# Other homes for three products, keys a slot later and gelus ahead of the third exponentials in a two-head attention kernel

### What is the reference?

```python
h = gelu(codebook[x] @ W1 + b1) @ W2 + b2              # x: 8 x 512 token ids, DIM 256, HID 1024
n = layernorm(h); tok, pos = n[..., :128], n[..., 128:]
q = rotate(pos @ Wq)                                   # 16 heads of 64
k, v = pos @ Wk, tok @ Wv                              # 4 key and value heads, 4 query heads to each
att = q k^T / 8 + slope * (i - j), causal
e = exp(att - max); att = e / (1 + sum(e))
h = h + (att v) @ Wo
n = layernorm(h)
h = h + gelu((n @ U1) @ V1 + b1f) @ U2 @ V2 + b2f      # rank 64, FF 1024
```

### What was edited?

Slots 6 and 7 of a batch are changed. The keys of the next batch's first four heads leave the end of slot 6 for the middle of slot 7. The last pair's queries (q, computed in slot 6) go to `c_bank` instead of `a_bank`, those keys also to `c_bank`, and the first half of d to `a_bank`. In the burst slot ScalarE loads the gelu table after the second exponentials, then takes u and the attention output, then the gelus, and only then the copy of the turned probabilities (`move`), the exponential table, the copy of g and the third exponentials. VectorE takes the low parts of k, u and d before `invert` and `normalize_first`, and only y after them. Every sum computed stays the same.

```diff
--- before.py
+++ after.py
@@ -574,14 +574,19 @@
 def middle(t):
 
     i, j = divmod(t, PAIRS)
-    return [({5: "y", 6: "u", 7: "d"}[j], i - 1, 0)] if 1 <= i < B and j in (5, 6, 7) else []
+    out = []
+    if j == PAIRS - 1 and i + 1 < B:
+        out.append(("k", (t + 1) // 2, 0))
+    if 1 <= i < B and j in (5, 6, 7):
+        out.append(({5: "y", 6: "u", 7: "d"}[j], i - 1, 0))
+    return out
 
 
 def late(t):
 
     i, j = divmod(t, PAIRS)
     out = []
-    if t % 2 == 0 and t // 2 + 1 < ALL // REP:
+    if t % 2 == 0 and j != PAIRS - 2 and t // 2 + 1 < ALL // REP:
         out.append(("k", t // 2 + 1, 0))
     if i + 1 < B and j == 3:
         out.append(("x", i + 1, 0))
@@ -679,9 +684,11 @@
 
         if (kind, n, m) in home:
             return home[kind, n, m]
-        if kind in "qx" or (kind, m) in (("y", 1), ("f", 2), ("f", 6)) or kind == "k" and n % 2 == 0:
-            return a_bank
-        return c_bank
+        if kind == "q":
+            return c_bank if n % PAIRS == 7 else a_bank
+        if kind == "k":
+            return a_bank if n == 0 or n % KVH == 2 else c_bank
+        return a_bank if kind == "x" or (kind, m) in (("y", 1), ("f", 2), ("f", 6), ("d", 0)) else c_bank
 
     before = {}
     for shared in (a_bank, c_bank):
@@ -891,19 +898,26 @@
                     high(*use)
                 if t < ALL_PAIRS:
                     exps(t, 1)
+                if burst(t):
+
+                    act.activation(spare[:, :], ident[:, 0:1], ACT.Gelu_apprx_tanh)
                 for use in middle(t):
                     high(*use)
                 if t >= 2:
                     o_part(t - 2)
-                if 1 <= t <= ALL_PAIRS:
+                if 1 <= t <= ALL_PAIRS and not burst(t):
                     move(2 * (t - 1))
-                if t < ALL_PAIRS:
+                if t < ALL_PAIRS and not burst(t):
                     exps(t, 2)
                 for use in late(t):
-                    high(*use)
-                    if use[0] == "f" and use[2] == KF - 1:
-
-                        act.activation(spare[:, :], ident[:, 0:1], ACT.Exp)
+                    if use[0] != "g":
+                        high(*use)
+                if burst(t):
+                    move(2 * (t - 1))
+
+                    act.activation(spare[:, :], ident[:, 0:1], ACT.Exp)
+                    high("g", t // PAIRS - 1, KF - 1)
+                    exps(t, 2)
 
             def y_part(half):
                 act.wait_ge(end_y_full, half + 1)
@@ -1042,7 +1056,8 @@
                     dve.wait_ge(c2_added, n + 1)
                     dve.wait_ge(d_full, 2 * n + m + 1)
                     two = h[:, n % 3, 2 * m:2 * m + 2, :]
-                    dve.tensor_tensor(two, c_bank.rearrange("p (t n) -> p t n", t=2), two, ALU.add).then_inc(d_added, 1)
+                    dve.tensor_tensor(two, bank_of(kind, n, m).rearrange("p (t n) -> p t n", t=2), two, ALU.add)\
+                        .then_inc(d_added, 1)
 
             def o_rest(p):
                 dve.wait_ge(o_high, p + 1)
@@ -1077,10 +1092,15 @@
                         low(*use)
                 if t < ALL_PAIRS:
                     minima(t, 2)
+                for use in middle(t):
+                    if use[0] != "y":
+                        low(*use)
+                if t < ALL_PAIRS:
                     invert(t, 1)
                     normalize_first(t)
                 for use in middle(t):
-                    low(*use)
+                    if use[0] == "y":
+                        low(*use)
                 if t >= 2:
                     o_rest(t - 2)
                 for use in late(t):
@@ -1343,7 +1363,7 @@
                     pe.wait_ge(z_low, n + 1)
                     for t in (2 * m, 2 * m + 1):
                         tok = slice(t * P, (t + 1) * P)
-                        mm = three(c_bank[:, (t % 2) * DIM:(t % 2 + 1) * DIM],
+                        mm = three(bank_of(kind, n, m)[:, (t % 2) * DIM:(t % 2 + 1) * DIM],
                                    [((z_hi[:, tok], z_lo[:, tok]), (g["v2_hi"][:, :], g["v2_lo"][:, :]))])
                     mm.then_inc(d_full, 1)
 
```

### What does the profiler show before the change?

How to read it: one execution, slowest core, us unless ns; L and a number is a source line. 1 busy time by engine, 2 the same in 40 slices (tenths; PEclk the granted TensorE clock), 3 DMA queues, 4 the chain that set the end, 5 groups by cost and what they waited for, 6 DMA issues and landing times.

```text
span 975.4 us, 17527 instructions
## 1 busy us (share of the span) xinstructions
PE 888.8 (91%) x6172; PEld 634.4 (65%) x6172; DVE 572.7 (59%) x1907; ACT 669.4 (69%) x1558; POOL 558.6 (57%) x471
## 2 busy tenths in 40 slices
PE   7999878889998998999989998999899998998897
PEld 6888755557754675467646765577556764675475
DVE  4665546666664667465836575566746664667324
ACT  6755348877667758776777668776877677758733
POOL 6000178778654767386737765686647674757330
PEclk9999989999989999999999999999999999999999
DMA  9333440001000010001000100010001000000000
GB/s 256 68 108 108 156 148 1 2 1 55 2 1 1 23 55 1 1 23 55 1 1 23 55 2 1 22 55 1 1 8 48 23 2 0 23 2 1 1 22 22
DMA packets 23605, 33.59 MB, mean 34 GB/s; under 512 B 2608, under 2 KB 20176, under 8 KB 23520
## 3 DMA queue, kind: packets, MB, share of 16 engines
q1 hardware_dynamic: 19760, 19.01, 6.1%
q0 software_dynamic: 3760, 13.48, 5.0%
HBM read 17.80 MB, written 14.68 MB: 33 GB/s over the span
## 4 chain that ended last, share of the span: by engine, by line
PE 66%; ACT 9%; DVE 7%; issue 5%; DMA 0%; POOL 0%; POOLq 0%; ACTq 0%; DVEq 0%
PE ps L1398 16%; PE ps L1379 15%; PE ps L1192 14%; PE ps L1366 13%; ACT turned_sb L829 5%; DVE probs L989 4%; PE ps L1340 3%; ACT probs L822 2%; PE ps L1334 1%; ACT L858 1%; PE ps L1335 1%; PE ps L1200 1%; ACT k_hi L841 1%; ACT ff L858 0%; PE ps L1271 0%
## 5 line engine op out<-in xcount | busy, mean ns | idle before, releaser
L780 POOL TENSOR_SCALAR probs<-probs,sums 128x512 f32<-128x512 f32 (+2 forms) x384 | 476.5, 1257 | 264.4 <-DVE sums L999 263.8
L989 DVE CUSTOM_DVE_ANT_0 probs<-ps,causal,slope 128x512 f32<-128x512 f32 (+3 forms) x512 | 260.8, 548 | 237.8 <-PE ps L1366 203.8
L822 ACT ACTIVATE probs<-probs 128x513 f32<-128x513 f32 (+3 forms) x512 | 283.1, 557 | 106.5 <-DVE probs L989 106.3
L1379 PEld LDWEIGHTS ps<-ident,probs 128*128 128x128 f32 x1280 | 137.7, 141 | 74.3 <-issue 74.1
L1379 PE MATMUL ps<-ident,probs 128*128 128x128 f32 x1280 | 166.9, 277 | 11.8 <-ACT turned_sb L829 9.6
L1398 PE MATMUL ps<-turned_sb,token_rows 128*64 128x512 f32 (+3 forms) x1024 | 167.8, 448 | 3.5 <-ACT turned_sb L829 2.6
L829 ACT ACTIVATE turned_sb<-ps 128x1280 f32<-128x1280 f32 x128 | 157.4, 1229 | 2.4 <-PE ps L1379 2.4
L1366 PE MATMUL ps<-k_hi,q_hi 64*128 64x512 f32 (+3 forms) x512 | 101.0, 390 | 14.7 <-DVE probs L989 12.1
L1398 PEld LDWEIGHTS ps<-turned_sb,token_rows 128*64 128x64 f32 x1024 | 64.9, 137 | 63.3 <-issue 42.5
L868 ACT ACTIVATE o_hi<-ps 128x512 fp32r<-128x512 f32 x64 | 38.3, 598 | 90.6 <-PE ps L1398 90.6
L822 ACT ACTIVATION_READ_ACCUMULATOR probs<-probs 128x1 f32 x512 | 98.5, 192 | 0.0
(11 more groups left out here) (228 smaller groups left out, 1548.6 us busy)
## 6 DMA issues: line engine op xcount, KB each, us to landing
out_dram<-token_rows SPq DMA_DIRECT2D x7, 512.0 KB, 2.9
token_table<-made SPq DMA_DIRECT2D x4, 768.0 KB, 4.0
rows<-in_L_tok_codebook_dram SPq DMA_DIRECT2D x4, 512.0 KB, 10.1
w_f<-in_L_tok_W_dram SPq DMA_DIRECT2D x8, 256.0 KB, 6.3
early_rows<-made SPq DMA_DIRECT2D x4, 512.0 KB, 3.0
early_values<-ff SPq DMA_DIRECT2D x4, 512.0 KB, 3.0
token_table<-ff SPq DMA_DIRECT2D x4, 512.0 KB, 4.9
wo_f<-in_L_attn_Wo_dram POOLq DMA_DIRECT2D x1, 1024.0 KB, 11.1
```

The lines of the kernel that those rows point to most:

```text
L780: ins = pool.tensor_scalar(at, at, recip[:, t % 2, e, SUM_AT[q]:SUM_AT[q] + 1], None, ALU.mult)
L822: act.activation(at, at, ACT.Exp, bias=least, scale=-1.0, accum_out=sums[:, t % 2, e, SUM_AT[q]:SUM_AT[q] + 1]).then_inc(exped, 1)
L989: dve.tensor_tensor_reduce(out=probs[:, s % P_RING, start:end], in0=bank(e)[:, UNIT_AT[q]:UNIT_AT[q] + P * (q + 1)], in1=causal[:, at], sc ...
L1379: mm = pe.transpose(turn_ps[:, K_AT[k] + P * (q - k):K_AT[k] + P * (q - k + 1)], probs[:, s % P_RING, P_AT[q] + P * k:P_AT[q] + P * (k + 1 ...
```

### How fast was the old version?

| | before |
|---|---|
| measured time, median of 3 runs | 977.92 us (977.29 to 979.5) |
| the profiled execution: its time / its span | 977.22 us / 975.4 us |
| TensorE matmul busy | 888.8 us (91%) |
| ScalarE busy | 669.4 us (69%) |
| VectorE busy | 572.7 us (59%) |
| GpSimd busy | 558.6 us (57%) |
| the chain that ended last: TensorE, ScalarE, VectorE, issue | 66%, 9%, 7%, 5% |
| gelu activation-table loads (line 858) | 7, 1283 ns each (median) |

### What did the forecast say?

TensorE was taken to set the pace where the change acts. Next scores 4.7 us earlier, less what slot 7 gives back, made about 3 us for each of 7 bursts, 21 us: 957 us, between 951 and 967.

### Did it help?

New time over old: 0.9756, so faster.

The changed kernel takes 953.22 us (median of 4 runs, 951.44 to 954.78) where the kernel before takes 977.61 us (973.49 to 979.5): the ratio is 0.9756, 95% interval 0.9718 to 0.9793, a gain of 24.4 us. The profiled execution took 952.1 us.

The account below looks back on a forecast made before the run.

Parts of the forecast that it names:

- The wait of 1.51 us before the queries: Slot 6: TensorE waits for the last rest of y; taking the queries out of y's bank gains 1.5 us.
- The first gelu input 2.5 us earlier: Slot 6: the first gelu input should start some 2.5 us earlier, 0.7 us of it only because the keys moved.
- Gelus ahead of copy, third exponentials and table load shorten the burst: Slot 6: first gelu input to next scores, 10.1 us before, should last about 8 us, about 7.6 us of it work.
- The next scores 4.7 us earlier: End of slot 6: the next slot's scores were to start about 4.7 us earlier.
- Slot 7 gives back the keys' 0.7 us and 1.3 us of late copy, less 0.5 us at the second half of d: Slot 7: keys cost 0.7 us, late copy about 1.3 us; the wait in d shrinks from 1.40 to about 0.9 us.
- About 3 us a burst, 21 us: Slots 6 and 7 together: about 3 us gained for each of 7 bursts, 21 us in sum.
- ScalarE's lag eating the gain: Slots after the burst: postponed ScalarE work costs about 4 us more per burst, giving 985 us; chance of slower 0.05.

### Why was the prediction right?

The main cause: TensorE sets the pace, and the change removes or shortens its waits for ScalarE and VectorE in the slots with the feed-forward products. Slot 6, in which the eight gelu inputs and their products (the burst) are made, falls from 23.92 to 20.00 us, slot 7 grows from 11.40 to 12.44 us, 2.88 us less for a batch, 20 us over seven. The largest part is the wait of 1.51 us for the rest of y, which the other bank for the queries removes; with that bank alone the kernel took 963.0 us. The rest of the 24.4 us is TensorE's clock, which fell to 1.2 GHz behind such waits in three batches of the kernel before (3.06, 1.49 and at least 0.97 us in its profile) and in none of batches 1 to 7 of the changed one.

The gain adds up from its parts, each row with one more of them, slots 6 and 7 together in a batch at full clock:

| kernel | slots 6 + 7 (us) | time (us) | ratio to before |
|---|---|---|---|
| before | 35.32 | 975.87 | 1 |
| queries of slot 6 in the other bank | 33.88 | 963.0 | 0.987 (0.984 to 0.9901) |
| and the new orders of ScalarE and VectorE | 32.83 | 955.32 | 0.9781 (0.9734 to 0.9827) |
| and the first half of d in the other bank | 31.96 | 953.08 | 0.9766 (0.9734 to 0.9798) |
| and the keys a slot later: the change | 32.44 | 953.22 | 0.9756 (0.9718 to 0.9793) |

The last time comes from another comparison, with before at 977.61 us.

- **The wait of 1.51 us before the queries is gained whole: right.** The queries' bank alone shortens slot 6 by 1.43 us and the time by 12.9 us; without it the change is 1.41 us a batch slower.
- **The first gelu input 2.5 us earlier: right in size, wrong in one part.** It starts 11.42 us into the slot instead of 13.78 us (batch 4), 2.36 us earlier. But 0.7 us of it was put down to the keys having left, and that is nothing: with the keys back in slot 6 it starts at 11.41 us, since they fit in the wait for the rest of u. What the prediction put there is given by VectorE's order, which it did not price: with VectorE's old order alone put back that wait is 1.95 us and the first gelu input starts 12.38 us into the slot (393.28 - 380.90); with the new order it is 1.01 us (before, behind the keys, 1.05 us). That the sum came out is luck in this part.
- **Gelus ahead of copy, third exponentials and table load shorten the burst: right.** From the first gelu input to the next scores it is 8.58 us instead of 10.14. With ScalarE's old order the first product of the gelus waits 1.46 us, slot 6 takes 22.01 us, and the time is 960.05 us.
- **The next scores 4.7 us earlier: too much.** It is 3.92 us. Most of the miss is the burst: its work was counted as 7.6 us and its length put at about 8, and it took 8.58 us though its timeline lists no wait after the first gelu input. The rows of the prediction belong to a batch in which the clock was low for part of slot 6 (25.41 us instead of 23.92), which was not noticed; that does not explain the miss, since the low clock came before the burst, which took 10.14 us at full clock too.
- **Slot 7 gives back the keys' 0.7 us and 1.3 us of late copy, less 0.5 us at the second half of d: 1.5 us, too much.** It is 1.04 us: the late copy costs 0.90 us, and the wait before the second half of d went from 1.40 to 0.80 us.
- **About 3 us a burst, 21 us: right, 2.88 us.** The two misses (0.8 us of gain and 0.5 us of loss too much) cancel for the most part. The measured 24.4 us is more because the clock, which the prediction did not count, adds about 4 us by what is left (5.5 us in the profile of the kernel before).
- **ScalarE's lag eating the gain: not so.** It cost 0.9 us a batch, where 4 us were needed.

VectorE's order puts u, k and d ahead of a reciprocal and a normalization (0.18 and 0.81 us in the trace). With the keys in slot 7 it decides: undone, TensorE waits 1.95 us for u and 1.73 us for the keys, both slots grow by 1.57 us together, the clock falls in most batches, and the change is worth next to nothing (973.13 us, ratio 0.9976, 0.9949 to 1.0003). And the moved keys gave nothing: with them alone put back the kernel took 953.08 us, and slots 6 and 7 together 0.48 us less for a batch.

In the slots of batches 1 to 7 each fall of the clock came at or right behind a wait of TensorE in slot 6 or at the end of slot 7. But a wait alone does not bring one: with ScalarE's old order put back TensorE waited 1.46 us in each of seven batches, and the clock held. Why it falls behind a given wait in one batch and not behind the same wait in the next stays open, and so does why the changed kernel is free of it.

The Trainium skill, "ScalarE: Activation LUTs", section "What ACT_TABLE_LOAD costs", counts a table load of about 1283 ns and a drain of about 1380 ns for each switch. The trace agrees on the load (1.28 us) and not on the drain: with the change whole the load ends at 386.54 us and the next activation starts at 386.55, and the exponentials before the load end at 385.24, where it starts at 385.26.

### What carries over to other kernels?

Where several products take turns in a buffer, look at which copy each one waits for: an idle buffer may be next to it, and one line then gains the whole wait. When a product is moved, price the wait that it sat in (work that fits in a wait costs nothing) and what it will wait for in its new place. Before reading a slot's length from one instance, compare it with the same slot in the other rounds; a longer one may have run at a lower clock.

### What was not expected of the hardware?

The granted clock fell to half behind waits of TensorE of 0.9 to 1.95 us, in one to six places of batches 1 to 7 where a profiled execution showed it, and not behind the same waits in the next batch. Waits of 1.40 us before the second half of d in the kernel before, and of 1.46 us with ScalarE's old order, were followed by no fall in any of these batches. The spread of the kernel before goes with it: 970.77 us at a mean clock of 0.996, 980.79 us at 0.984. The changed kernel stayed at 0.993 to 0.994 and within 3.3 us in 4 runs. Its longest waits in slots 6 and 7 are 1.01 and 0.90 us; but the kernel with ScalarE's old order, with 1.46 us, stayed at 0.994 to 0.995, so shorter waits are not shown to be the reason.
